# Linear attention's values: one load over 128 partitions with 16 outermost, in place of two with four heads outermost

### What is the reference?

```python
def _gla_forward(x, Wq, Wk, Wv, gk_w1, gk_w2, gk_b2, Wg, g_norm_w, Wo):      # H = 4, x: (8, 256, 128)
    q = (x @ Wq).reshape(B, T, H, Dk) * Dk ** (-0.5)                          # Dk = 16
    k = (x @ Wk).reshape(B, T, H, Dk)
    v = (x @ Wv).reshape(B, T, H, Dv)                                         # Dv = 32
    gk = (jax.nn.log_sigmoid(x @ gk_w1 @ gk_w2 + gk_b2) / GATE_NORM).reshape(B, T, H, Dk)

    def step(S, qkvg):
        qt, kt, vt, gt = qkvg
        S = jnp.exp(gt)[..., None] * S + kt[..., None] * vt[..., None, :]
        ot = jnp.einsum('bhk,bhkv->bhv', qt, S)
        return (S, ot)
    _, o = jax.lax.scan(step, S0, (tm(q), tm(k), tm(v), tm(gk)))
    o = jnp.swapaxes(o, 0, 1)
    g = (x @ Wg).reshape(B, T, H, Dv)
    o = o * jax.lax.rsqrt(jnp.mean(o * o, axis=-1, keepdims=True) + EPS) * g_norm_w
    return (o * (g * jax.nn.sigmoid(g))).reshape(B, T, H * Dv) @ Wo
...
# behind it, per batch element: two layers of local attention with an MLP, a delta-rule attention,
# and an attention whose values and outputs go through gated experts (8 heads x 8 experts, 128x128 each)
```

### Which lines change?

The two loads per turn become one over all 128 partitions. The partition's number, which was (half, head, key channel), becomes (key channel, half, head), so that the source has the 16 repeats as its outermost dimension, then the 8 rows, then two channels of 256 values. The semaphore's count per turn goes from 32 to 16. To match, the columns of the query, key and decay weights, those of the value weights, and the constant that sums over key channels are permuted ahead of the launch. The order of turns is the same.

```diff
--- before.py
+++ after.py
@@ -40,7 +40,7 @@
     i, j = np.arange(P)[:, None], np.arange(P)[None, :]
     out = {"ident": (i == j), "headsum": (i // DK == j // DK)}
 
-    half, head = np.arange(P) // (GH * GK), np.arange(P) // GK % GH
+    half, head = np.arange(P) // GH % GVH, np.arange(P) % GH
     col = head * GVH + half
     strips = 8 * np.arange(4)[None, :, None] + col[:, None, None] == np.arange(32)[None, None, :]
     out["gla_sum"] = strips * float(GK) ** -0.5
@@ -1110,7 +1110,7 @@
     def gkv(b, j):
         qk, (slot, use) = banks.of("gqk", b), kv_of(b, j)
         kv = m.kv[slot]
-        v.wait_ge(s.kv_in[slot], 32 * use)
+        v.wait_ge(s.kv_in[slot], 16 * use)
         v.wait_ge(s.gdecay, nth("gz", b))
         v.chain(tt(kv[:, :, :], kv[:, :, :], spread(filled(qk)[:, T:2 * T], 1, 2), ALU.mult))
 
@@ -1785,10 +1785,8 @@
                 sp.wait_ge(o.filled, o.fill)
             else:
                 sp.wait_ge(s.gsum, before * (GJ // 4 - 1) + at + 1)
-        for a in range(GVH):
-            src = values_dram[b % 2].rearrange("(h a j) t -> a h j t", h=GH, a=GVH)[a, :, j:j + 2, :]
-            dst = m.kv[slot][a * GH * GK:(a + 1) * GH * GK, :, :]
-            nc.sync.dma_start(dst, spread(src, 1, GK)).then_inc(s.kv_in[slot], 16)
+        src = values_dram[b % 2].rearrange("(g j) t -> g j t", j=GJ)[:, j:j + 2, :]
+        nc.sync.dma_start(m.kv[slot][:, :, :], spread(src, 0, GK)).then_inc(s.kv_in[slot], 16)
 
     def gsend(b):
         bank = banks.of("gsend", b)
@@ -1872,10 +1870,10 @@
     f = {k: np.asarray(v) for k, v in x.items()}
     rows = lambda a: np.broadcast_to(a[None], (P, *a.shape))
     a = {"x": f["L0_attn_x"]}
-    twice = lambda w: np.tile(w, (1, GVH))
+    twice = lambda w: np.tile(w.reshape(-1, GH, GK).transpose(0, 2, 1)[:, :, None, :], (1, 1, GVH, 1)).reshape(-1, P)
     a["wq_gla"], a["wk_gla"], a["gk2"] = twice(f["L0_attn_Wq"]), twice(f["L0_attn_Wk"]), twice(f["L0_attn_gk_w2"])
-    a["gkb"] = np.tile(f["L0_attn_gk_b2"], GVH)[:, None]
-    a["gk1"], a["wv_gla"] = f["L0_attn_gk_w1"], f["L0_attn_Wv"]
+    a["gkb"] = twice(f["L0_attn_gk_b2"][None, :]).T
+    a["gk1"], a["wv_gla"] = f["L0_attn_gk_w1"], f["L0_attn_Wv"].reshape(D, GH, GVH, GJ).transpose(0, 2, 1, 3).reshape(D, P)
     r = np.arange(P)
     channel = r % 8 // GVH * GV + r % GVH * GJ + r // 8 % 4 * 4 + r // 32
     a["wg_gla"], a["wo_gla"] = f["L0_attn_Wg"][:, channel], f["L0_attn_Wo"][channel]
```

### What does the profiler show before the change?

How to read it: one execution, slowest core, us unless ns; L and a number is a source line. 1 busy time by engine, 2 the same in 40 slices (tenths; PEclk the granted TensorE clock), 3 DMA queues, 4 the chain that set the end, 5 groups by cost and what they waited for, 6 DMA issues and landing times.

```text
span 1360.8 us, 31248 instructions
## 1 busy us (share of the span) xinstructions
PE 1207.0 (89%) x11890; PEld 955.2 (70%) x11890; DVE 962.8 (71%) x1950; ACT 722.1 (53%) x2060; POOL 847.7 (62%) x1157
## 2 busy tenths in 40 slices
PE   5787868999889889989979899979998898999998
PEld 3454556777668668867867777766777776887786
DVE  4759788876778867776767776669576686676544
ACT  5687954656446653446754565435474454443332
POOL 3636364787567735867447775476754975774772
PEclk9789989999889999999999999979898899999999
DMA  6101066554446454845546735666546564667783
GB/s 241 34 26 42 12 237 196 165 193 142 126 154 221 129 175 145 280 154 183 175 152 190 240 108 172 188 190 190 164 125 194 168 217 135 219 217 248 250 279 112
DMA packets 90675, 230.88 MB, mean 170 GB/s; under 512 B 9376, under 2 KB 15648, under 8 KB 90400
## 3 DMA queue, kind: packets, MB, share of 16 engines
q1 hardware_dynamic: 90384, 228.30, 52.3%
q10 hardware_dynamic: 144, 0.59, 0.1%
HBM read 225.71 MB, written 3.15 MB: 168 GB/s over the span
## 4 chain that ended last, share of the span: by engine, by line
PE 38%; DVE 25%; DMA 13%; ACT 12%; issue 7%; POOL 4%; SPq 1%; DVEq 0%; ACTq 0%; POOLq 0%
PE bank L899 9%; PE bank L946 8%; DMA ogate<-gates 7%; DVE ogate L1352 5%; DMA vgate<-gates 3%; PE bank L827 3%; DMA kv<-values 3%; DVE dy L1210 3%; PE bank L612 2%; ACT prob L1463 2%; PE bank L917 2%; PE bank L936 2%; POOL vgate L1748 1%; PE bank L927 1%; PE bank L707 1%
## 5 line engine op out<-in xcount | busy, mean ns | idle before, releaser
L1748 POOL TENSOR_TENSOR vgate<-vgate,xT 128x512 f32<-128x512 f32 x256 | 329.3, 1311 | 144.5 <-DMA vgate<-gates 144.2
L899 PE MATMUL bank<-wv,vgate 128*128 128x128 f32 x2048 | 264.4, 285 | 3.5 <-POOL vgate L1748 3.2
L899 PEld LDWEIGHTS bank<-wv,vgate 128*128 128x128 f32 x2048 | 254.6, 200 | 11.4 <-issue 6.8
L946 PE MATMUL bank<-ogate,wo 128*128 128x256 f32 x1024 | 251.6, 393 | 3.4 <-DVE ogate L1352 2.0
L946 PEld LDWEIGHTS bank<-ogate,wo 128*128 128x128 f32 x1024 | 195.2, 196 | 40.7 <-issue 14.3
L1352 DVE TENSOR_TENSOR ogate<-ogate,bank 128x1024 f32<-128x1024 f32 x128 | 153.3, 1213 | 49.6 <-DMA ogate<-gates 30.5
L1463 ACT ACTIVATE prob<-prob,mx 128x128 f32<-128x128 f32 (+1 forms) x256 | 96.0, 377 | 72.9 <-DVE mx L1059 72.7
L1630 ACT ACTIVATE mprob<-bank,mmin 128x256 f32<-128x256 f32 x128 | 59.4, 468 | 133.2 <-DVE mmin L1341 133.0
L1681 POOL TENSOR_TENSOR rot<-rot 128x512 f32<-128x512 f32 x64 | 81.7, 1277 | 65.5 <-DVE rot L1035 65.5
L612 PE MATMUL bank<-wqkv,hT 128*128 128x512 f32 x192 | 108.1, 664 | 4.5 <-ACT hT L1399 2.8
L1726 POOL TENSOR_TENSOR dlt<-dlt,step 128x126 f32<-128x126 f32 (+22 forms) x248 | 95.5, 385 | 19.4
(11 more groups left out here) (227 smaller groups left out, 2478.5 us busy)
## 6 DMA issues: line engine op xcount, KB each, us to landing
vgate<-gates SPq DMA_DIRECT2D x128, 512.0 KB, 4.3
ogate<-gates SPq DMA_DIRECT2D x128, 512.0 KB, 4.4
wv<-in_wv_moe SPq DMA_DIRECT2D x128, 256.0 KB, 4.7
wo<-in_wo_moe SPq DMA_DIRECT2D x128, 256.0 KB, 4.9
kv<-values SPq DMA_DIRECT2D x128, 128.0 KB
local<-in_local SPq DMA_DIRECT2D x1, 1715.0 KB, 9.6
wqkv<-in_wqkv SPq DMA_DIRECT2D x2, 768.0 KB, 6.5
x<-in_x SPq DMA_DIRECT2D x8, 128.0 KB, 3.2
```

What stands on the lines that cost most here:

```text
L899: i = nc.tensor.matmul(out[:, n * D:(n + 1) * D], xg[:, e, n * P:(n + 1) * P], m.wv[slot][:, e, :], start=(q, n, e) == (0, 0, 0), stop=(q, ...
L946: i = nc.tensor.matmul(out[:, 0:T], m.wo[slot][:, e, :], cg[:, e, :], start=(h, q, e) == (0, 0, 0), stop=(h, q, e) == (MH - 1, 1, EQ - 1))
L1748: i = tt(gate[:, e:e + half, :], gate[:, e:e + half, :], spread(m.xT[b % 2][:, :], 1, half), ALU.mult)
```

### How fast was the old version?

| | us |
|---|---|
| median of three runs (1359.67 to 1363.4) | 1362.3 |
| the profiled execution's own time | 1362.17 |
| its span in the trace | 1360.8 |
| TensorE busy (matmul) | 1207.0 (89%) |
| VectorE busy | 962.8 (71%) |
| GpSimd busy | 847.7 (62%) |
| ScalarE busy | 722.1 (53%) |
| DMA engines, share of the span, queue of SyncE | 52.3% |
| mean granted clock of TensorE, of full speed | 0.951 |

### What happened to the run time?

New time over old: 0.9585, so faster.

The changed kernel takes 1305.2 us (median of 4 runs, 1297.44 to 1308.86) where the kernel before takes 1361.0 us beside it (4 runs, 1357.34 to 1363.4): a ratio of 0.9585 with a 95% interval from 0.9535 to 0.9634, so 56 us or 4.2% less.

A forecast was written before the change was run, and what follows sets the result against it. No engine bounds all of the kernel; where the change acts, late data does. 10 us directly and 12 us indirectly sum to 22 us of 1362, so 1340 us was forecast, with a range from 1318 to 1356.

The forecast's parts named there:

- Two tenths of the engines busy at some 80 GB/s, read as one engine for each of four heads: Where only value loads are in flight: four heads outermost keep one DMA engine each busy, three to four of 16.
- The saved issues are slack on SyncE's queue: On SyncE's queue: the change removes 64 issues of 0.51 us, 33 us there, mostly slack.
- Old loads delay what follows in the queue: Behind value loads in the queue: gate rows need 10.1 us instead of 4.3.
- The direct term: VectorE's waits for values: 34 us of the chain, about 16 would go; idle time only 22.9, so 10 us counted.
- The indirect term: Value loads among the experts' loads: delays reaching TensorE through GpSimd, 11 to 28 us would go, 12 us counted.
- The factors of that term: Among the experts' loads: 28 pairs, one in three 6 us delays reaching TensorE (56 us), a fifth to half surviving.
- The strongest other side of the forecast: Value loads: repeated rows come no faster, bursts delay weights equally; about 1362 us, at worst 1370; within 0.3% 0.07, slower 0.03.

### Why was the prediction wrong in size?

The main cause of the outcome is the one that was forecast: the value loads had four heads outermost in their source and used about a quarter of the DMA engines; with sixteen outermost most of the engines are busy. The proof is a kernel that keeps the two loads per turn and the 128 issues of before and has sixteen outermost in each: 1303.2 us, 0.9569 [0.9542, 0.9597] of the time before, which is all of the gain (the changed kernel: 1305.2 us, 0.9585 [0.9535, 0.9634]). What failed is the size: the sum was 10 us for values that come late and 12 us for loads held up behind them, and the runs showed 32 and 21 us.

- **Two tenths of the engines busy at some 80 GB/s, read as one engine for each of four heads:** right. With sixteen outermost mostly seven to nine tenths are busy, with eight outermost three to five. The Trainium skill, "DMA: Bandwidth & Descriptors", section "Rules for kernel authors", says that an outermost dimension of a size c below 16 confines the whole DMA to at most c engines; the three traces agree.
- **The saved issues are slack on SyncE's queue:** right. Keeping all 128 issues cost nothing (1303.2 against 1305.2 us).
- **Old loads delay what follows in the queue:** right. A load of gate rows behind eight of them landed 11.7 us after its issue, in the changed kernel the same load 3.9 us.
- **The direct term, values that come late, sized at 10 us:** too small by a factor of three; this is the step that failed most. With the old narrow loads kept in the queue and only the wait for values gone, the kernel took 1323.6 us beside 1355.8 us, so 32 us (26 to 41 us by the interval of the ratio). The forecast had 34 us for this wait from the chain of waits, halved it to 16, and then cut it to 10 because VectorE's own idle time in front of the values is only 22.9 us. That idle time did not bound the cost: removing it gave more than it. In the same trace the waits for gate rows were shorter too, though the narrow loads were still there (GpSimd 134.3 in place of 144.2 us, VectorE 24.1 in place of 30.5 us), so part of what late values cost may have stood under the names of other waits. How the rest comes about is not shown.
- **The indirect term, loads held up behind, sized at 12 us:** too small. Widening the same loads when nobody waits for the values gave 21 us (1323.6 to 1302.2 us). The term reached TensorE only through GpSimd, whose wait for gate rows fell from 144.2 to 104.3 us with the change. VectorE's wait for its own gate rows was put at nothing without a reason: it was 30.5 us and fell to 8.2 us, and in the chain of waits these rows had 6.5% (88 us), twice GpSimd's 3.2%, and have 3.0% (39 us) after.
- **The factors of that term:** the count was off. It took 28 pairs of turns among the experts' loads; 40 of the 128 value loads are issued ahead of the first gate rows, so 22 pairs are left, whose delays of 6 us by one in three make 44 us and not 56. That between a fifth and a half of it survives the next wait is not refuted: 21 us are about half of 44. It gives 9 to 22 us with the right count, and the 12 us counted were near its low end. No run isolates this share. In the one stretch followed all of the delay survived: the gate rows landed 7.8 us sooner in the changed kernel and its lead grew by 8.2 us.
- **TensorE's clock, missing from the sum:** on the same 11890 matmuls TensorE was busy 30.1 us less (1207.0 to 1176.9 us), the experts' matmuls took 279 instead of 285 ns and 383 instead of 393 ns in the mean, and the mean granted clock rose from 0.951 to 0.976. These two executions are the extremes: the kernel before showed 0.951 to 0.967 over all its runs, and the changed kernel 0.972 to 0.976. In one stretch before the change TensorE stood 4.45 us, the granted clock fell from 1.00 to 0.50, and sixteen matmuls took 3.52 us; after the change it neither stood nor slowed there, and the same sixteen took 2.05 us. The Trainium skill, "TensorE: Matmul & The Clock Gate", Part 1, describes the throttled clock as the default state that activity releases; the trace agrees, with 0.50 in the window behind the one in which TensorE did 0.10 us of work, and 1.00 again two windows on.

The two terms as measured, 32 and 21 us, make 53 us, which is the gain of the kernel with wide loads that nobody waits for (1355.8 to 1302.2 us). They hold in this order: with wide loads the wait for values costs next to nothing (1305.2 against 1302.2 us, on different chips), with narrow ones 32 us. The clock is not a third term beside them: what it cost is inside both. How much it is stays open. No run changed the clock by itself, and where only the spread of loads was changed that nobody waits for, TensorE's busy time hardly moved in the traces, one execution each: 1186.6 against 1183.3 us with the wait for values gone, and 1188.5 against 1190.8 us with such loads added to the changed kernel, though the second pair's times differ by 2.3%. So in these traces the gain from loads no longer held up shows almost wholly as shorter waits.

The strongest other side of the forecast was that reads of the same rows by all engines come no faster, or push the weights back. It did not come. Where only value loads are in flight, about 3.6 engines' worth of time moved 0.89 MB in 12 us before, and about 5.0 moved 1.05 MB after; as an estimate from these, a busy engine moved 20 GB/s before and 17 after. So each engine is a little slower, and far more of them work at once. The weights land after a median of 4.7 us, where they took 4.7 (`wv`) and 4.9 us (`wo`) before.

### What carries over to other kernels?

Look at the outermost dimension of every DMA's source and destination. The loads here that left most DMA engines idle were not only slow themselves: they held up the wide loads behind them in the queue, and cost 21 us even when nobody waited for them. The first factor of two in spread helped most; eight outermost gave 1307.5 us where sixteen gave 1305.2. When sizing such a repair in a kernel of fixed order, don't cap a late load's cost at the idle time of the engine that waits for it: here 22.9 us of idle time stood against 32 us of gain, and the share in the chain of waits, 34 us, was nearer. Add the waits of all consumers of that queue, and look behind each idle stretch of TensorE for slow matmuls.

### What was not expected of the hardware?

- Extra loads of 16.8 MB in 128 issues that nobody waits for, on a queue that was busy for 54.6% of 16 engines' span, cost 2.1% of the time when spread wide (ratios 0.9795 against 0.9585) and 4.4% when narrow (1.0024 against 0.9585), which is the whole gain of the change.
- Eight outermost suffice nearly: VectorE's wait for values was 10.6 us where sixteen leave 3.5, yet the time differs by 2 us, inside both intervals.
